# Early table, first expert weights and places moved in a routed node-and-expert kernel

## What was changed

`PLACE_SLOT` goes from 19 to 18 (the mask is made one slot earlier as well, in slot 17). The early table is computed in three pieces in slots 40, 41 and 42, behind the places of group 3, and no longer in slot 54; its scratch is in `xg`, since the old place is in use by then. ScalarE and VectorE make the weights of expert tiles 0 and 1 in slots 51 to 54, inside the node stage. `BETWEEN` goes from 3 to 5.

```diff
-PLACE_SLOT = 19
+PLACE_SLOT = 18
-BETWEEN = 3
+BETWEEN = 5
...
+        table = xg[:, :, :, :].rearrange("p b h r -> p (b h r)")
+        early_a = table[:, 0:EARLY * E].rearrange("p (s e) -> p s e", e=E)
...
             for slot in range(LAST_SLOT):                      # ScalarE
+                if slot == TILES + 2:
+                    act.wait_ge(S["early_table"], 1)
+                    act.wait_ge(S["w1_in"], 16 * E)
+                if slot in (TILES + 2, TILES + 4):
+                    s = (slot - TILES - 2) // 2
+                    e = act.value_load(slot_ei[0:1, s:s + 1], min_val=0, max_val=E - 1)
+                    high_weights(s, s, e)
...
-            act.wait_ge(S["early_table"], 1)
-            act.wait_ge(S["w1_in"], 16 * E)
-            for s in range(2):
-                e = act.value_load(slot_ei[0:1, s:s + 1], min_val=0, max_val=E - 1)
-                high_weights(s, s, e)
...
-            ROUTING = ((ROUTE_SLOT, route_first), (ROUTE_SLOT + 1, route_second), (ROUTE_SLOT + 2, route_mask),
-                       (PLACE_SLOT, route_places))
+            TABLE_SLOT = GROUP * (EARLY_GROUPS - 1) + PLACE_SLOT + 1
...
                 for g in range(GROUPS):                        # VectorE
-                    for at, part in ROUTING:
-                        if slot == GROUP * g + at:
-                            part(g)
-                    if g == EARLY_GROUPS - 1 and slot == GROUP * g + PLACE_SLOT:
-                        dve.wait_ge(S["dest_ready"], EARLY_GROUPS)
-                        then(dve.tensor_copy(early_fill[:], fill[:]))
-                    if g == GROUPS - 2 and slot == GROUP * g + PLACE_SLOT:
-                        table_counts(early_fill)
-                        table_sums()
-                        table_rows(0, EARLY)
+                    if slot == GROUP * g + ROUTE_SLOT:
+                        route_first(g)
+                    if slot == GROUP * g + ROUTE_SLOT + 1:
+                        route_second(g)
+                        route_mask(g)
+                    if slot == GROUP * g + PLACE_SLOT:
+                        route_places(g)
+                if slot == TABLE_SLOT:
+                    dve.wait_ge(S["dest_ready"], EARLY_GROUPS)
+                    then(dve.tensor_copy(early_fill[:], fill[:]))
+                    table_counts(early_fill)
+                    table_sums()
+                if slot == TABLE_SLOT + 1:
+                    table_experts()
+                if slot == TABLE_SLOT + 2:
+                    table_rows()
+                if slot in (TILES + 3, TILES + 5):
+                    s = (slot - TILES - 3) // 2
...
+                    e = dve.value_load(slot_ei[0:1, s:s + 1], min_val=0, max_val=E - 1)
+                    low_weights(s, s, e)
...
-            e = dve.value_load(slot_ei[0:1, 0:1], min_val=0, max_val=E - 1)
-            low_weights(0, 0, e)
             leads(0, 0, 16)
             softmax(0, 0, 0)
             split_x(0, 0)
             leads(1, 1, 16)
-            e = dve.value_load(slot_ei[0:1, 1:2], min_val=0, max_val=E - 1)
-            low_weights(1, 1, e)
```

More of the change, by code:

```diff
@@ L257, in gnn_ffn_kernel @@
         b2_bc = view(at_b2, E * D)
-        cmp_a = view(at_cmp, SLOT_TILES * E).rearrange("p (s e) -> p s e", e=E)
-        cmp_b = view(at_cmp + SLOT_TILES * E, SLOT_TILES * E).rearrange("p (s e) -> p s e", e=E)
         slot_f = view(at_cmp + 2 * SLOT_TILES * E, SLOT_TILES)
         same_e = view(at_cmp + 2 * SLOT_TILES * E + SLOT_TILES, SLOT_TILES)
+        table = xg[:, :, :, :].rearrange("p b h r -> p (b h r)")
+        early_a = table[:, 0:EARLY * E].rearrange("p (s e) -> p s e", e=E)
+        early_b = table[:, EARLY * E:2 * EARLY * E].rearrange("p (s e) -> p s e", e=E)
+        early_same = table[:, 2 * EARLY * E + EARLY:2 * EARLY * E + 2 * EARLY]
+        early_f = table[:, 2 * EARLY * E:2 * EARLY * E + EARLY]
         at_late = at_cmp + 2 * SLOT_TILES * E + 2 * SLOT_TILES
@@ L613, in _, with high_weights @@
             act.activation(fw[:, 6, :], fw[:, 9, :], ACT.Sqrt).then_inc(S["sqrt_out"], 1)
+            def high_weights(s, b, e):
+                if later(s, 2):
+                    act.wait_ge(S["h_ps"], KH * (s - 1))
+                act.copy(w1cur[:, b, 0, :], w1r[:, bass.ds(e * EW, EW)]).then_inc(S["wcur_high"], 1)
             for slot in range(LAST_SLOT):
+                if slot == TILES + 2:
[5 more added lines that the diff above has]
+                    high_weights(s, s, e)
                 if slot < TILES:
@@ L657, in tanh @@
                 act.activation(half_tanh[:, b, :], lead[:, b, 1, :], ACT.Tanh, scale=0.5).then_inc(S["tanh_ready"], 1)
[L659 to L662, removed]
             def gelu(s, b, m, n=TILE):
@@ L935, in late_sums, with before_table @@
                 then(dve.tensor_tensor(jump_late, base[:, 1:2 * E + 1], base[:, 0:2 * E], ALU.subtract))
-            def before_table(first, end):
+            def before_table(first, end, same_e):
                 n = end - first
@@ L955, in late_rows @@
                 dve.tensor_scalar(slot_ei[:, EARLY:SLOT_TILES], slot_e[:, EARLY:SLOT_TILES], float(E - 1), None, ALU.min)
-                before_table(EARLY, SLOT_TILES)
+                before_table(EARLY, SLOT_TILES, same_e)
                 then(dve.tensor_reduce(slot_f[:, 0:LATE], late_a[:, :, :], AX_X, ALU.add))
@@ L960, in late_rows, with table_experts @@
                                   ALU.min).then_inc(S["late_table"], 1)
[L962 to L966, removed]
+            def table_experts():
+                size = [P, EARLY, E]
+                then(dve.tensor_tensor(early_a, slot_no[:, 0:EARLY].unsqueeze(2).to_broadcast(size),
                                        cum[:, 1, 4:4 + E].unsqueeze(1).to_broadcast(size), ALU.is_ge))
[L968 to L973, removed]
+                dve.tensor_reduce(slot_e[:, 0:EARLY], early_a, AX_X, ALU.add)
+                then(dve.tensor_tensor(early_b, early_a, jump[:, :].unsqueeze(1).to_broadcast(size), ALU.mult))
+                dve.tensor_scalar(slot_ei[:, 0:EARLY], slot_e[:, 0:EARLY], float(E - 1), None, ALU.min)
+                then(dve.tensor_reduce(early_f, early_b, AX_X, ALU.add))
@@ L974, in table_rows @@
+            def table_rows():
+                before_table(0, EARLY, early_same)
+                then(dve.scalar_tensor_tensor(early_f, slot_no[:, 0:EARLY], float(TILE), early_f, ALU.mult, ALU.add))
                 dve.memset(early[:], 0.0)
-                then(dve.tensor_scalar(cum[:, 0, 3:4 + E], cum[:, 1, 3:4 + E], float(end), None, ALU.min))
+                then(dve.tensor_scalar(cum[:, 0, 3:4 + E], cum[:, 1, 3:4 + E], float(EARLY), None, ALU.min))
                 then(dve.tensor_tensor(early[:, 0:E], cum[:, 0, 4:4 + E], cum[:, 0, 3:3 + E], ALU.subtract))
-                dve.tensor_copy(slot_row[:, first:end], slot_f[:, 0:n]).then_inc(S["early_table"], 1)
+                dve.tensor_copy(slot_row[:, 0:EARLY], early_f).then_inc(S["early_table"], 1)
@@ L979, in _, with low_weights @@
+            def low_weights(s, b, e):
+                if later(s, 2):
+                    dve.wait_ge(S["h_ps"], KH * (s - 1))
+                dve.tensor_copy(b1cur[:, b, :], b1t[:, bass.ds(e * KH, KH)])
+                dve.wait_ge(S["wcur_high"], s + 1)
+                dve.tensor_tensor(w1cur[:, b, 1, :], w1r[:, bass.ds(e * EW, EW)], w1cur[:, b, 0, :].bitcast(F32),
+                                  ALU.subtract).then_inc(S["wcur_low"], 1)
             dve.wait_ge(S["consts"], 1)
             dve.tensor_scalar(valid[:], node_id[:, 0:1], float(TAIL), None, ALU.is_lt)
-            ROUTING = ((ROUTE_SLOT, route_first), (ROUTE_SLOT + 1, route_second), (ROUTE_SLOT + 2, route_mask),
-                       (PLACE_SLOT, route_places))
+            TABLE_SLOT = GROUP * (EARLY_GROUPS - 1) + PLACE_SLOT + 1
@@ L1001, in _ @@
                 for g in range(GROUPS):
-                    for at, part in ROUTING:
-                        if slot == GROUP * g + at:
-                            part(g)
-                    if g == EARLY_GROUPS - 1 and slot == GROUP * g + PLACE_SLOT:
-                        dve.wait_ge(S["dest_ready"], EARLY_GROUPS)
-                        then(dve.tensor_copy(early_fill[:], fill[:]))
-                    if g == GROUPS - 2 and slot == GROUP * g + PLACE_SLOT:
-                        table_counts(early_fill)
-                        table_sums()
-                        table_rows(0, EARLY)
+                    if slot == GROUP * g + ROUTE_SLOT:
[16 more added lines that the diff above has]
+                    s = (slot - TILES - 3) // 2
+                    if s == 0:
+                        dve.wait_ge(S["w1_in"], 16 * E)
+                        dve.wait_ge(S["b1_in"], 16 * KH)
+                        dve.wait_ge(S["early_table"], 1)
+                    e = dve.value_load(slot_ei[0:1, s:s + 1], min_val=0, max_val=E - 1)
+                    low_weights(s, s, e)
```

(5 more changed lines are left out.)

## The program it belongs to

```python
deg = zeros(N).at[dst].add(1.0); dc = deg / (N - 1)
feats = concat([dc*W_deg+b_deg, (dc*noise*0.1+dc)*W_bet+b_bet, (1/(dc+1e-8))*W_clo+b_clo, sqrt(dc)*W_eig+b_eig])
x = x + (relu(feats @ gW1 + gb1) @ gW2 + gb2)
xn = layernorm(x) * gamma + beta
logits = xn @ Wr + br                    # 8 experts
top_vals, top_idx = top_k(logits, 2); w = softmax(top_vals)
for e in range(8):
    h = gelu(xn @ W1[e] + b1[e])         # 256 -> 512
    y += (h @ W2[e] + b2[e]) * w_full[..., e]   # 512 -> 256
x = x + y
```

## Where the time went without the edit

| what | value |
| --- | --- |
| median of 3 runs | 574.06 us (572.42 to 578.04) |
| the profiled execution's own time, and its span | 574.09 us, 572.2 us |
| busy: TensorE, VectorE, ScalarE, GpSimd | 519.6, 465.8, 394.2, 321.7 us |
| share of the last chain: TensorE, VectorE, GpSimd | 60%, 14%, 10% |
| TensorE busy, granted clock, 108 to 184 us | 74.20 of 76 us, 1.00 |
| the same, 184 to 203 us | 15.71 of 19 us, 0.95 |
| the same, 203 to 229 us | 21.42 of 26 us, 0.89 |
| the same, 229 to 240 us | 10.86 of 11 us, 0.72 |
| the same, 240 to 330 us | 89.84 of 90 us, 1.00 |
| the same, 330 to 570 us | 225.92 of 240 us, 0.99 |

### Profiler output for the unedited kernel

The page is one execution under the profiler, slowest core; times in us unless marked ns, Lnnn a source line. Parts: engine busy times, 40 slices in busy tenths (PEclk is TensorE's granted clock), DMA queues, the critical chain, the costliest instruction groups (busy, mean ns, idle before and its releaser), DMA issues.

```text
span 572.2 us, 16082 instructions
## 1 busy us (share of the span) xinstructions
PE 519.6 (91%) x4773; PEld 491.2 (86%) x4774; DVE 465.8 (81%) x1207; ACT 394.2 (69%) x912; POOL 321.7 (56%) x305
## 2 busy tenths in 40 slices
PE   1679879999999886999999999999999999999991
PEld 1559876877778886999999999999999999999991
DVE  5999997677778779788888888788887887888870
ACT  3999602665566455587887887887887877877861
POOL 6001010037777774788888697545956644655675
PEclk9999879999999979799999999999999999999996
DMA  3930028259974472576665565534654553544544
GB/s 68 270 126 2 2 61 283 83 165 311 311 250 168 139 252 84 113 161 132 127 115 96 98 107 85 92 69 64 109 85 74 89 86 67 89 74 79 98 51 52
DMA packets 58190, 68.50 MB, mean 120 GB/s; under 512 B 12963, under 2 KB 44909, under 8 KB 58014
## 3 DMA queue, kind: packets, MB, share of 16 engines
q0 software_dynamic: 20736, 27.13, 27.6%
q1 hardware_dynamic: 37406, 40.78, 25.7%
HBM read 31.52 MB, written 36.34 MB: 119 GB/s over the span
## 4 chain that ended last, share of the span: by engine, by line
PE 60%; DVE 14%; POOL 10%; issue 7%; DMA 5%; ACT 1%; POOLq 1%; DVEq 0%; ACTq 0%; SPq 0%
POOL routed L526 9%; PE bank L1287 9%; PE bank L1288 9%; PE bank L1289 9%; PE bank L1306 7%; PE bank L1307 7%; PE bank L1305 7%; DVE arena L755 6%; PE bank L1274 4%; PE bank L1241 3%; PE bank L1207 2%; DMA out_dram<-arena,y_row 2%; DVE arena L759 2%; DMA xg<-routed 1%; DMA arena<-in_dst_dram 1%
## 5 line engine op out<-in xcount | busy, mean ns | idle before, releaser
L553 POOL DMA_INDIRECT out_dram<-arena,y_row x104 | 180.7, 1738 | 30.8 <-issue 28.1
L668 ACT ACTIVATE hbuf<-bank,b1cur 128x256 f32<-128x256 f32 (+1 forms) x224 | 97.8, 463 | 70.9 <-PE bank L1289 70.9
L526 POOL DMA_INDIRECT routed<-arena,dest x98 | 103.1, 1053 | 75.2 <-DVE dest L893 45.6
L1287 PE MATMUL bank<-xth,w1cur 128*128 128x256 f32 (+1 forms) x448 | 128.8, 288 | 9.1 <-DVE xtl L1044 9.1
L1289 PE MATMUL bank<-xth,w1cur 128*128 128x256 f32 (+1 forms) x448 | 127.7, 285 | 0.0
L1288 PE MATMUL bank<-xtl,w1cur 128*128 128x256 f32 (+1 forms) x448 | 127.6, 285 | 0.0
L1305 PE MATMUL bank<-w2h,hth 128*128 x432 | 126.1, 292 | 0.2 <-DVE htl L1055 0.2
L1306 PE MATMUL bank<-w2l,hth 128*128 x432 | 121.5, 281 | 0.0
L1307 PE MATMUL bank<-w2h,htl 128*128 x432 | 121.5, 281 | 0.0
L1287 PEld LDWEIGHTS bank<-xth,w1cur 128*128 128x128 f32 x448 | 86.7, 194 | 11.2 <-DVE xtl L1044 5.4
L1289 PEld LDWEIGHTS bank<-xth,w1cur 128*128 128x128 f32 x448 | 86.9, 194 | 0.0
(11 more groups left out here) (217 smaller groups left out, 922.6 us busy)
## 6 DMA issues: line engine op xcount, KB each, us to landing
xg<-routed SPq DMA_DIRECT2D x52, 259.0 KB
arena<-in_x_dram SPq DMA_DIRECT2D x6, 896.0 KB, 7.6
w2l<-in_L_ffn_W_dram SPq DMA_DIRECT2D x1, 4096.0 KB, 18.3
w1r<-in_L_ffn_W_dram SPq DMA_DIRECT2D x8, 512.0 KB, 5.7
out_dram<-arena SPq DMA_DIRECT2D x7, 512.0 KB, 5.4
routed<-pad_rows SPq DMA_DIRECT2D x9, 259.0 KB, 3.9
out_dram<-arena SPq DMA_DIRECT2D x6, 384.0 KB
out_dram<-arena,y_row POOLq DMA_INDIRECT x108
```

What stands on the lines that cost most here:

```text
L526: pool.indirect_dma_start(out=routed[:, :], out_offset=bass.IndirectOffsetOnAxis(dest[0:rows, g % RINGS, k, j:j + 1], 0), in_=ring[g % RIN ...
L553: pool.indirect_dma_start(out=out[:, :], out_offset=bass.IndirectOffsetOnAxis(y_row[:, row, h:h + 1], 0), in_=ybuf[:, q, h, :], in_offset= ...
L668: act.activation(hbuf[:, b, m, 0:n], bank[2 + 2 * b + m // 2][:, (m % 2) * TILE:(m % 2) * TILE + n], ACT.Gelu, bias=b1cur[:, b, m:m + 1]). ...
L1287: pe.matmul(o, w1cur[:, b, 0, cols], xth[:, b, k, 0:n], start=(k == 0), stop=False)
```

## Timing with the edit

The kernel now needs 2.8% more time.

The changed kernel took 591.02 us (587.79 to 592.64, 4 runs) against 573.65 us of the kernel before (572.42 to 578.04, 4 runs): a ratio of 1.0282, with a 95% interval of 1.0211 to 1.0353. The profiled execution took 592.64 us, its span is 590.8 us with a mean granted clock of 0.957 (before: 574.09 us, 572.2 us, 0.971). The range of the prediction ended at 576.0 us.

A forecast was written before the change was run, and what follows sets the result against it. The prediction took GpSimd's scatters, ahead of the gathers and TensorE's warming matmuls, to bound the kernel where the change acts. It forecast 574.1 less 0.9 and perhaps half a microsecond less of waiting: 572.7 us, range 568.5 to 576.0.

The forecast's parts named there:

- GpSimd's scatters bound the kernel here: Ahead of the experts: scatters of groups 0 to 3 run back to back, 121.74 to about 192 us; gathers land at 202.29.
- only an earlier first scatter moves that chain: Scatters, gathers, warming matmuls before the experts: places in slot 18 skip 0.80 us on VectorE, gaining 0.8 to 1.0 us.
- The table in the node slots: Early table, some 4.9 us into VectorE's idle time: last node slot some 2 us later, inside the gathers' wait; no gain itself.
- The weights of tiles 0 and 1: On VectorE before the first expert matmul: 1.23 us each, claimed hidden behind TensorE's warming matmuls.
- Four more scatters ahead of output 0: On GpSimd: 1.27 us each, 5.1 us, fit a 6.12 us gap; output 0 not delayed, nothing shortened.
- The strongest way to the other side: Before the gathers land: TensorE idles and its clock falls, or the table delays last places past 202 us; about 577 us.

## Afterwards

### Why the prediction was wrong

The measured time, 591.0 us against 573.7 us before, lies above the range of 568.5 to 576.0 us. The main cause is the places in slot 18 with the mask in slot 17: moved alone in the kernel before, they took it from 575.95 to 588.73 us (ratio 1.0234). They do so in two ways. TensorE sets the pace of the node stage: before the change it was busy for 97.90 of the 103 us from 100 to 203 us. It works in program order, and the eight place matmuls now wait 2.2 to 2.7 us in each of the first five groups (2.17 us in the first, 0.40 us before) for a mask that follows the second selection; the matmuls of the next tiles wait behind them, and VectorE waits for those. So the added idle time of TensorE is added to the stage: 1.77 us more of it in the first group, and with places and mask moved alone and the clock still full the stretch from there to the next places took 16.10 us and not 14.32. With this wait filled with 34 matmuls of no use, so that the granted clock stays at 1.00, that kernel still takes 1.7 to 1.8 us more from the places of each of the first four groups to the next (15.9 to 16.1 against 14.2 to 14.3 us), and 582.79 us in all against 573.81. And where TensorE idles through the wait, the granted clock falls behind it in some groups, four 128x256 matmuls then take 1.91 us and not 1.03, and the stretch from the places of one group to those of the next grows again (in the changed kernel 19.12 us against 15.93 filled for groups 2 to 3, 20.59 against 14.24 for groups 4 to 5): filling the wait in the whole changed kernel brought it from 591.02 to 582.07 us. The Trainium skill, page "TensorE: Matmul & The Clock Gate", section "Part 1: The HAM clock gate (the "warmup" mystery)", has the array at one of two rates, 1.2 or 2.4 GHz, by how busy it has been; the trace agrees, with those 1.91 and 1.03 us.

Point by point:

- The prediction held that GpSimd's scatters bound the kernel here, and that "only an earlier first scatter moves that chain", worth 0.8 to 1.0 us. This is the step that failed. It priced the move of the places on VectorE alone, where it was right: from the second tile's sum to the first places VectorE needs 28.5 us and not 29.3. It did not follow the places to TensorE, where the wait for the mask went from 0.40 to 2.17 us, and it put the cost there at nothing. The scatters were only little ahead: behind the last places TensorE had waited 3.4 us for the gathers (198.9 to 202.3 us). The last places now ended at 221.9 us, far past that, and set the start of the experts.
- The table in the node slots would delay the last node slot by some 2 us, in VectorE's idle time of 1.3 to 1.6 us per group, and give its 4.9 us back in the tail. The delay was 3.0 us (17.19 against 14.21 us from the places of group 3 to those of group 4, with the table moved alone). That agrees with the idle time of VectorE in this group before, two waits of 1.27 and 0.64 us, of which the forecast counted one. The gift was 0.3 us (9.63 against 9.96 us in the last stretch). In slot 54, its place before, the table had run while the last group's norm and logits were still being made; with it gone VectorE waited 3.33 us for these logits. The kernel with this move alone took 576.47 us against 573.81.
- The weights of tiles 0 and 1 would stay hidden behind the warming matmuls. Ahead of the last routing they are not: with table, weights and five tiles but not the places moved, the stretch from group 4 to 5 took 12.82 us, against 10.95 with the table alone. That kernel took 580.90 us against 575.95 (1.0116; the table alone 1.0060, and the intervals meet, so the weights' share of the time is read from the trace and not shown by the times). Nor was it nothing to take them out of the tail: of the seven profiled kernels, the three with early weights and five tiles ahead of output 0 need, behind the last places, 369.7 to 369.9 us, and the four without them 372.8 to 374.3. In these traces the first matmul behind the late table, which waits for VectorE, starts 26.6 to 27.4 us after the last places in the former and 29.9 to 31.3 us in the latter, which points at the weights (1.23 us each on VectorE) and not at GpSimd's tiles; no run parts the two.
- Four more scatters ahead of output 0 would fit and change nothing. Nothing contradicts it: GpSimd idled 20.03 us there after them, and TensorE kept as busy as before from 330 us on. No run moved them alone.
- The strongest way to the other side named a falling clock ahead of the gathers, or last places past 202 us by the table, at about 577 us. The clock did fall and the places did pass 202 us, but from a wait of TensorE in every group, which it did not name, and so it fell some 14 us short.

### What to carry to other kernels

When a step is moved a slot earlier on one engine, follow the semaphore to the engine that serves it and ask what stands behind that instruction in its program order: a wait of 2 us there is paid by everything behind it, once per group. Ahead of moving work out of a tail, look at what the engine would wait for next: only the part beyond that wait comes back, while the same work in a balanced loop costs nearly its whole length beyond the idle time there. And if an idle TensorE is suspected, fill the wait with matmuls of no use: it parts the wait from the clock in one run.

### What the runs showed of the hardware that was not expected

- Idle times of 2.2 to 2.7 us of TensorE were followed by the lower level of the granted clock, but not each time: with the places moved alone the four 128x256 matmuls behind the first wait (2.17 us) took 1.03 us, and the group took 16.10 us; behind the second (2.36 us) they took 1.92 us, and the group 17.88 us; behind the fourth (2.17 us) again 1.03 us. What decides between the two stays open. In the changed kernel the stretch from 190 to 200 us had a mean granted clock of 0.59. In the kernel before, with waits of 0.4 us, it was 1.00 from 100 to 200 us.
- The time of a kernel with more work on TensorE was the steadier one: four runs of the changed kernel with its wait filled lie within 581.95 and 582.31 us, four of the unfilled one within 587.79 and 592.64 us.
